# Delta chunk order and a shared first norm in a four-stage transformer kernel

## The chip, the cores and the metric

The kernel runs on one core of a Trainium2 chip. The metric is device time in microseconds (us) of one launch. A core has engines that run programs of their own and meet through semaphores: TensorE (PE, matmuls and transposes), VectorE (DVE), ScalarE (ACT), GpSimd (POOL), and SyncE (SP), which issues the transfers.

## The reference

The input x is 8 sequences of 512 tokens by 512 values. Four stages are applied one after another, each between two layer norms and with a residual:

```python
x = x + _layernorm(_L0_attn_ref(_layernorm(x)))   # gated delta rule, 6 heads of 64
x = x + _layernorm(_L0_ffn_ref(_layernorm(x)))    # ternary weights, hidden 2048
x = x + _layernorm(_L1_attn_ref(_layernorm(x)))   # rope, causal softmax, 16 heads
x = x + _layernorm(_L1_ffn_ref(_layernorm(x)))    # FP4 weights, SwiGLU, hidden 1408
...
def step(S, inputs):                              # the delta rule, one token
    S = S * exp(g_t)
    kv = einsum('bhk,bhkv->bhv', k_t, S)
    u = b_t * (v_t - kv)
    S = S + einsum('bhk,bhv->bhkv', k_t, u)
    o_t = einsum('bhk,bhkv->bhv', q_t * scale, S)
```

## The kernel before

Each stage is a function with a loop over the 8 sequences (a trip for each) in a block of its own. Between two blocks stand a barrier of all engines and a clearing of the stage's semaphores. Matrices are mostly cut into a high and a low half-precision part, and a product is then three matmuls.

**The layer norm ahead of a stage** is `LayerNormFront`. DVE takes statistics (L169) and scales the tokens (L196); POOL takes the root (`rstd`); PE transposes by 16 matmuls (L219); ACT writes the high part of four tiles (`cut_hi`, L226) and DVE the low part (`cut_lo`, L231). Each stage has its own norm object with its own buffers. In the ternary, the rope and the FP4 stage the norm of sequence i+1 is made inside trip i; the norm of sequence 0 is made at the start of the stage's main block, ahead of the trips, and the last trip makes none.

**The delta stage** (`delta_attention`, names da_) works on a sequence in four chunks of 128 tokens. Trip i does the recurrence over the four chunks of sequence i, and in the same chunk intervals makes for sequence i+1 (`nxt`) what its next trip needs. PE's order in a chunk interval is: `state_products` (L731), `first_products` of nxt (L631), `turn_values` (transposes of nxt's values and keys into the banks that are named da_b), `solve` (L742), `last_products` (L631), `outputs` (L753 for the state, L757 for the output), then `differences` (L623) of the chunk that follows:

```python
def differences(i, c):
    wait(pe, ev["rg_ready"], i, c + 1)
    if c >= 1:
        wait(pe, ev["vn_ready"], i, c)
        wait(pe, ev["kd_ready"], i, c)
```

DVE's order is: `right_side` (L1291 twice, L1295, da_rhs), `decay_state` (L1298, da_t), six lower blocks of nxt (L1224, da_NL), `new_state` (L1303, da_S), `output` (L1307, da_o), scaled values (L1246, da_vn) and scaled keys (L1250, da_kd) of nxt, which read what `turn_values` wrote, six attention blocks of nxt (L1224, da_AT), and a sum of squares (L1143). In chunk 0 a key decay (L1217) stands ahead of the values, and the residual of sequence i-1 is added (`post_add`); in chunk 1 the norm of sequence i+2 is applied (`normalise`, L196, in trips 0 to 5). At a trip's start PE makes four groups of norm transposes (L219), the last of which wait for vn, kd and AT of the last chunk.

**The ternary stage** (`ternary_ffn`, tf_) begins with a preparation block (tq_): 16 weight tiles come by transfers into tq_stage, ACT takes magnitudes (L1534) and signs (L1537), PE sums them by groups (L1548), DVE makes scales (L1557) and rounds. Ahead of these transfers SP copies the delta stage's result, `mixed`, to x (L2682). The main block follows.

**The rope stage** (`rope_attention`, ra_) starts with small transfers (biases, tables, mask matrices), casts on POOL (L2179) and clearings; its projections (L1916 to L1918) are evacuated by DVE with the bias (L2194), then table products on DVE and POOL (L2141). **The FP4 stage** (`fp4_ffn`, fp_) decodes its weights inside the first trip; four tiles (`BEFORE_TRIP`) are decoded on DVE ahead of the trips, two before and two between the norm's low cuts. Each tile waits for its words and scales (fp_scl).

## Time and profile before

| what | us |
| --- | --- |
| median of three runs (3654.89 to 3669.61) | 3655.13 |
| the profiled execution, its own time | 3663.52 |
| its span in the trace | 3661.5 |
| PE busy | 3142.4 (86%) |
| DVE busy | 2140.9 (58%) |
| ACT busy | 1131.5 (31%) |
| POOL busy | 924.7 (25%) |
| granted TensorE clock, mean | 0.916 |

A busy PE is not one at full speed: its clock has two levels, 1.2 and 2.4 GHz, and the granted clock of a stretch (1.00 is 2.4 GHz throughout) says how they mix. A row of windows gives a stretch and its length, the busy time of PE, PE's weight loads, DVE, ACT and POOL with their instructions (x), the granted clock, the DMA engines' busy share and GB/s. A row of the timeline gives start, duration, engine, line and operation, and shows in brackets how long the engine stood idle before the instruction and what released it. Over the span the four stages lie one after another: delta to 1320 us, the ternary preparation to 1390 and its main block to 1931, rope to 2906, FP4 to the end.

### The profile page before, as it was taken

The numbers are of one execution on the slowest core, as the hardware profiler recorded it, in microseconds if no ns is written. First come the engines' busy times: TensorE is split into PE (matmuls) and PEld (weight loads), VectorE is DVE, ScalarE is ACT, GpSimd is POOL, SyncE is SP. The second block draws the span as 40 slices with busy tenths as digits, with TensorE's granted clock in tenths as the row PEclk, the third lists the DMA queues.
The fourth block names the chain that finished last, engine by engine and source line by source line (L and its number), as shares of the span: only waits on it lengthen the run. The fifth ranks groups of instructions, "written<-read, shape, count | busy, mean of one in ns | idle before, by whom it ended". The sixth has DMA issues, their size and how long they took to land. (4 is left out here: it accounts for less than half of the span.)

```text
span 3661.5 us, 70723 instructions
## 1 busy us (share of the span) xinstructions
PE 3142.4 (86%) x28567; PEld 1791.7 (49%) x28608; DVE 2140.9 (58%) x4148; ACT 1131.5 (31%) x2102; POOL 924.7 (25%) x716
## 2 busy tenths in 40 slices
PE   4799999899998726999996888888888689999998
PEld 2567767677676602444443434444444234444443
DVE  4555645656545268888887666766677563233322
ACT  3134232332331133333332344333433232122221
POOL 0111211312112014677772111111111051111111
PEclk9899889999898557999998999999999799999999
DMA  2000110101000033000000000000000140000000
GB/s 86 13 13 2 36 36 3 36 2 36 24 2 25 24 126 115 1 0 0 0 1 21 1 2 1 1 1 1 1 1 1 31 113 12 11 11 11 11 12 23
DMA packets 40853, 78.02 MB, mean 21 GB/s; under 512 B 4104, under 2 KB 8968, under 8 KB 40584
## 3 DMA queue, kind: packets, MB, share of 16 engines
q1 hardware_dynamic: 40584, 74.06, 6.3%
q8 instruction: 215, 3.52, 0.4%
q14 instruction: 54, 0.44, 0.0%
HBM read 57.27 MB, written 16.78 MB: 20 GB/s over the span
## 5 line engine op out<-in xcount | busy, mean ns | idle before, releaser
L2608 DVE SCALAR_TENSOR_TENSOR fp_h<-fp_up,fp_silu 128x512 f32<-128x512 f32 x88 | 60.8, 691 | 397.0 <-PE fp_up L2491 201.4
L2109 ACT ACTIVATE ra_prob<-ra_t 128x512 f32<-128x512 f32 (+3 forms) x512 | 196.7, 438 | 163.4 <-PE ra_t L1988 159.5
L2220 DVE TENSOR_REDUCE ra_mx<-ra_s 128x1 f32<-128x128 f32 x448 | 194.2, 475 | 86.4 <-PE ra_s L1963 82.6
L2564 POOL TENSOR_TENSOR fp_h_lo<-fp_h,fp_h_hi 128x512 f16<-128x512 f32 x88 | 107.8, 1224 | 517.4 <-ACT fp_h_hi L2540 517.4
L1186 DVE SCALAR_TENSOR_TENSOR da_acc<-da_b,da_taps,da_acc 128x511 f32<-128x511 f32 (+2 forms) x216 | 160.3, 744 | 113.4 <-ACT da_acc L905 107.7
L1609 PE MATMUL tf_y<-tf_w,tf_h_lo 128*128 128x512 bf16 x512 | 194.6, 380 | 12.9 <-DVE tf_h_lo L1731 11.6
L1608 PE MATMUL tf_y<-tf_w,tf_h_hi 128*128 128x512 bf16 x472 | 179.8, 381 | 24.0 <-DVE tf_h_lo L1731 23.9
L1686 POOL TENSOR_TENSOR tf_sq<-tf_h 128x512 f32<-128x512 f32 x120 | 178.2, 1485 | 84.3 <-DVE tf_h L1726 83.1
L1629 PE MATMUL tf_z<-tf_xT_hi,tf_w 128*128 128x512 f16 x512 | 195.9, 383 | 1.4 <-DVE tf_xT_lo L231 1.4
L1630 PE MATMUL tf_z<-tf_xT_lo,tf_w 128*128 128x512 f16 x512 | 195.6, 382 | 0.0
L1691 POOL TENSOR_TENSOR tf_total<-tf_total,tf_sq 128x512 f32<-128x512 f32 x120 | 170.2, 1418 | 9.4
L1726 DVE TENSOR_TENSOR tf_h<-tf_relu 128x512 f32<-128x512 f32 x128 | 136.5, 1067 | 52.9 <-ACT tf_relu L1657 49.9
L1657 ACT ACTIVATE tf_relu<-tf_z 128x512 f32<-128x512 f32 x128 | 76.4, 597 | 292.2 <-PE tf_z L1630 278.2
L2003 PE MATMUL ra_at<-ra_prob,ra_val 128*32 128x512 f32 (+3 forms) x1024 | 165.1, 468 | 0.0
L2006 PE MATMUL ra_den<-ra_prob,ra_tally 128*32 128x512 f32 (+3 forms) x1024 | 165.1, 468 | 0.0
L1960 PE MATMUL ra_s<-ra_kT,ra_qT 64*128 64x128 f16 x448 | 76.3, 337 | 95.3 <-DVE ra_mx L2220 89.7
L2489 PE MATMUL fp_gate<-fp_xT_hi,fp_w_hi 128*128 128x512 f16 x352 | 136.6, 388 | 19.9 <-ACT fp_silu L2536 15.6
L700 PE MATMUL da_b<-da_X,da_PB 64*64 64x32 f32 x2304 | 149.5, 228 | 0.2
L702 PE MATMUL da_b<-da_PB,da_X 64*64 64x32 f32 x2304 | 149.0, 228 | 0.0
L1916 PE MATMUL ra_t<-rw_w_hi,ra_xT_hi 128*128 128x512 f16 x384 | 145.8, 380 | 1.5 <-DVE ra_xT_lo L231 1.4
L1917 PE MATMUL ra_t<-rw_w_lo,ra_xT_hi 128*128 128x512 f16 x384 | 145.5, 379 | 0.0
L1918 PE MATMUL ra_t<-rw_w_hi,ra_xT_lo 128*128 128x512 f16 x384 | 145.5, 379 | 0.0
(387 smaller groups left out, 8204.7 us busy)
## 6 DMA issues: line engine op xcount, KB each, us to landing
fp_words<-fp_words SPq DMA_DIRECT2D x33, 256.0 KB
da_x_in<-x SPq DMA_DIRECT2D x8, 1024.0 KB, 5.5
da_x_res<-x SPq DMA_DIRECT2D x8, 1024.0 KB, 5.5
mixed<-da_x_res SPq DMA_DIRECT2D x8, 1024.0 KB, 4.3
io_x<-mixed SPq DMA_DIRECT2D x8, 1024.0 KB, 13.5
out<-io_x SPq DMA_DIRECT2D x8, 1024.0 KB, 4.3
fp_scl<-fp_scales SPq DMA_DIRECT2D x33, 128.0 KB
tq_stage<-W_fc_T SPq DMA_DIRECT2D x16, 256.0 KB, 5.2
```

Source lines behind the costliest of these rows:

```text
L700: pe.matmul(bank[r, q * 32:(q + 1) * 32], PB[r, g, q, :], sides(X[:, m:m + 1, :], n, 1)[r, 0], start=True, stop=True)
L1186: dve.scalar_tensor_tensor(out=ac, in0=B[bank][:, 0:T - back], scalar=taps[:, n, TAPS - 1 - back:TAPS - back], in1=ac, op0=ALU.mult, op1=A ...
L1608: pe.matmul(y_ps[t][:, :], hh[:, n % 2, tok], w2[:, n, :], start=(n == 0), stop=False)
L1609: mm = pe.matmul(y_ps[t][:, :], hl[:, n % 2, tok], w2[:, n, :], start=False, stop=(n == HC0 - 1))
L1629: pe.matmul(z_ps[n % 2][:, :], w1[:, k, hid], ln.hi[:, k, :], start=(k == 0), stop=False)
L1630: mm = pe.matmul(z_ps[n % 2][:, :], w1[:, k, hid], ln.lo[:, k, :], start=False, stop=(k == KC - 1))
L1686: pool.tensor_tensor(total[:, :] if n == 0 else sq[:, :], h[:, n % 2, :], h[:, n % 2, :], ALU.mult).then_inc(ev["sq_ready"].sem, 1)
L1691: pool.tensor_tensor(total[:, :], total[:, :], sq[:, :], ALU.add).then_inc(ev["total_ready"].sem, 1)
L2003: pe.matmul(at_ps[a_ * HD:(a_ + 1) * HD, k * P:T], val[:, k, 2 * j + e, :], wedge(j, e, k), start=(k == 0), stop=(k == TT - 1))
L2006: mm = pe.matmul(den_ps[b * HD:(b + 1) * HD, k * P:T], tally[:, g, :], wedge(j, e, k), start=(g == 0 and k == 0), stop=(g == QUADS - 1 and ...
L2109: act.activation(wedge(j, e, k), t_ps[step(j, k, e) % RING][:, k * P:T], ACT.Exp, scale=SCORE_SCALE).then_inc(ev["exp_done"].sem, 1)
L2220: dve.reduce_max(mx[:, j % 2, t, e:e + 1], banks[e][:, 0:(t + 1) * P], AX).then_inc(ev["mx_ready"].sem, 1)
```

## The change

Two things change. In the delta stage DVE's order inside a chunk interval becomes: right side, state decay, four lower blocks, (key decay in chunk 0), scaled values, two lower blocks, new state, scaled keys, output, attention blocks. A wait for DVE's own right side is added ahead of the scaled values, which overwrite a buffer that it reads.

And the three later stages get norm objects that share one set of buffers (`NormBuffers`, names io_). A stage is handed its own norm and that of the stage after it, and `following` picks in a trip whose norm is made: that of the next sequence, or in the last trip the next stage's first. The ternary stage's own first norm is made in its preparation block, at the head of each engine's program there; the norm at the start of the three main blocks, and `BEFORE_TRIP`, are gone.

```diff
 # delta_attention, DVE, chunk loop of a trip
-                        lower_blocks(nxt, c)
+                        lower_blocks(nxt, c, range(NG - 1))
+                        if c == 0:
+                            key_decay(nxt, chain)
+                        wait(dve, ev["rhs_ready"], i, c + 1)
+                        scaled_values(nxt, c)
+                        lower_blocks(nxt, c, (NG - 1,))
                     if c + 1 < TT:
                         new_state(i, c)
+                    if not last:
+                        scaled_keys(nxt, c)
                     output(i, c)
                     if not last:
-                        if c == 0:
-                            key_decay(nxt, chain)
-                        scaled_values(nxt, c)
-                        scaled_keys(nxt, c)
                         attention_blocks(nxt, c)
...
 # ternary_ffn, preparation block: POOL, ACT, PE, DVE, each ahead of its own work
+                ln.rstd(pool, 0)
...
+                ln.hi_cut.open(act)
+                ln.cut_hi(act, 0)
...
+                ln.turned.open(pe)
+                ln.transposes(pe, 0)
...
+                dve.wait_ge(x_first, 16)
+                ln.normalise(dve, 0)
+                ln.cut_lo(dve, 0)
...
 # ternary_ffn and rope_attention: whose norm a trip makes
+        def following(i, last):
+            return (nxt, 0) if last else (ln, i + 1)
...
-                if not last:
-                    ln.cut_hi(act, i + 1)
+                norm, n = following(i, last)
+                norm.cut_hi(act, n)
...
 # the norm ahead of the trips: out of all three main blocks
-            ln.transposes(pe, 0)
...
-            ln.cut_hi(act, 0)
...
-            ln.normalise(dve, 0)
-            ln.cut_lo(dve, 0)
...
 # the kernel's top
+        shared = NormBuffers(s)
+        def front(prefix, **kind):
+            return LayerNormFront(Scope(nc, ctx, prefix), x_sb, consts[0], consts[3], banks=[], buffers=shared, **kind)
+        tf_ln, ra_ln, fp_ln = front("tn"), front("rn", rms=RMS_EPS), front("fn", order=by_nibble)
```

The first place is DVE in the delta stage, chunk 2 of a trip that prepares a next sequence. Before, from the right side to the sum of squares:

```order
L1295 TENSOR_TENSOR da_rhs<-da_vn,da_decayed 128x384
L1298 TENSOR_TENSOR da_t<-da_S,da_et 128x192
L1224 SCALAR_TENSOR_TENSOR da_NL<-da_E,da_ncj,da_b 128x128 x6
L1303 TENSOR_TENSOR da_S<-da_t,da_recur 128x192
L1307 TENSOR_TENSOR da_o<-da_decayed,da_qs 128x384
L1246 TENSOR_TENSOR da_vn<-da_b,da_nk 128x384
L1250 TENSOR_TENSOR da_kd<-da_b,da_kdc 128x384
L1224 SCALAR_TENSOR_TENSOR da_AT<-da_E,da_cj,da_b 128x128 x6
L1143 TENSOR_REDUCE da_ms<-da_sq 128x6
```

The same place in the changed kernel (its lines are a few numbers further down):

```order
L1298 TENSOR_TENSOR da_rhs<-da_vn,da_decayed 128x384
L1301 TENSOR_TENSOR da_t<-da_S,da_et 128x192
L1228 SCALAR_TENSOR_TENSOR da_NL<-da_E,da_ncj,da_b 128x128 x4
L1249 TENSOR_TENSOR da_vn<-da_b,da_nk 128x384
L1228 SCALAR_TENSOR_TENSOR da_NL<-da_E,da_ncj,da_b 128x128 x2
L1306 TENSOR_TENSOR da_S<-da_t,da_recur 128x192
L1253 TENSOR_TENSOR da_kd<-da_b,da_kdc 128x384
L1310 TENSOR_TENSOR da_o<-da_decayed,da_qs 128x384
L1228 SCALAR_TENSOR_TENSOR da_AT<-da_E,da_cj,da_b 128x128 x6
L1147 TENSOR_REDUCE da_ms<-da_sq 128x6
```

The values went from behind the output to between the fourth and the fifth lower block, the keys from behind them to ahead of the output.

The second place is PE at the boundary from the ternary to the rope stage. Before, from the ternary stage's last sums on:

```order
L1617 MATMUL tf_ms<-const_ones_col,tf_total 128x1 x4
L1756 UNCONDITIONAL_BRANCH
L1910 UNCONDITIONAL_BRANCH
L219 MATMUL ra_s<-const_ident,ra_ln_x 128x128 x8
L219 MATMUL ra_tp<-const_ident,ra_ln_x 128x128 x4
L219 MATMUL ra_s<-const_ident,ra_ln_x 128x128 x4
L1916 MATMUL ra_t<-rw_w_hi,ra_xT_hi 128x512
L1917 MATMUL ra_t<-rw_w_lo,ra_xT_hi 128x512
L1918 MATMUL ra_t<-rw_w_hi,ra_xT_lo 128x512
```

In the changed kernel the same stretch is this:

```order
L1638 MATMUL tf_ms<-const_ones_col,tf_total 128x1 x4
L1773 UNCONDITIONAL_BRANCH
L1930 UNCONDITIONAL_BRANCH
L1936 MATMUL ra_t<-rw_w_hi,io_xT_hi 128x512
L1937 MATMUL ra_t<-rw_w_lo,io_xT_hi 128x512
L1938 MATMUL ra_t<-rw_w_hi,io_xT_lo 128x512
```

The 16 transposes are gone from the start of the rope stage; they stand in two groups of 8 among the last down projections (tf_y) of the ternary stage's last trip.

The third place is ACT at the start of the ternary preparation. Before:

```order
L1415 UNCONDITIONAL_BRANCH
L1526 UNCONDITIONAL_BRANCH
L1534 ACTIVATE tq_w_abs<-tq_stage 128x1024
L1537 ACTIVATE tq_w_sign<-tq_stage 128x1024
```

And in the changed kernel:

```order
L1421 UNCONDITIONAL_BRANCH
L1534 UNCONDITIONAL_BRANCH
L230 ACTIVATE io_xT_hi<-tq_tp 128x512 x4
L1544 ACTIVATE tq_w_abs<-tq_stage 128x1024
L1547 ACTIVATE tq_w_sign<-tq_stage 128x1024
```

Four high cuts of the norm now stand ahead of the first tile's magnitudes.

## Rows read from the trace of the kernel before

**Rows 1.** The page: granted clock in 40 slices of the span, in tenths.

```profile
PEclk9899889999898557999998999999999799999999
```

**Rows 2.** Windows: the delta stage.

```profile
0.00:1320.00 1320.00, 1128.05 (x15424) 847.27 (x15424) 701.85 (x1606) 381.23 (x668) 229.69 (x168) 0.88 0.07 24
```

**Rows 3.** Windows of four delta chunk intervals, the second with the norm (L196).

```profile
1118.91:1130.11 11.20, 9.33 (x98) 7.18 (x97) 7.25 (x22) 1.36 (x3) 2.30 (x2) 1.00 0.40 146
678.34:690.98 12.64, 9.95 (x102) 7.56 (x100) 10.14 (x26) 1.43 (x3) 2.61 (x2) 1.00 0.41 134
690.98:706.09 15.11, 12.63 (x92) 9.33 (x93) 7.34 (x21) 1.47 (x3) 0.83 (x1) 0.66 0.19 67
528.63:546.06 17.43, 15.76 (x102) 11.43 (x99) 9.19 (x26) 1.48 (x3) 2.30 (x2) 0.58 0.31 95
```

**Rows 4.** Windows: sum over three chunk intervals in each of seven trips.

```profile
sum 281.08, PE 238.16 PEld 176.50 DVE 182.70 ACT 38.99 POOL 42.84; mean PE 34.02 PEld 25.21 DVE 26.10 ACT 5.57 POOL 6.12
```

**Rows 5.** Timeline of a chunk 2 in the delta stage (DVE and PE).

```profile
698.29 0.56 DVE L1307 TENSOR_TENSOR da_o<-da_decayed,da_qs 128x384 f32<-128x384 f32 x1 [2.39 <-PE da_qs L757]
...
699.23 0.55 DVE L1250 TENSOR_TENSOR da_kd<-da_b,da_kdc 128x384 f32<-128x384 f32 x1
699.70 1.63 DVE L1224 SCALAR_TENSOR_TENSOR da_AT<-da_E,da_cj,da_b 128x128 f32<-128x128 f32 x6
...
699.93 0.48 PE L623 MATMUL da_b<-da_future,const_ident 128*128 128x384 bf16 x1 [1.67 <-DVE da_kd L1250]
```

**Rows 6.** Timeline: the first right-side instruction of chunk 1 and of chunk 2.

```profile
677.28 0.56 DVE L1291 TENSOR_TENSOR da_decayed<-da_recur,da_eg 128x384 f32<-128x384 f32 x1 [0.66 <-PE da_qs L731]
...
689.94 0.54 DVE L1291 TENSOR_TENSOR da_decayed<-da_recur,da_eg 128x384 f32<-128x384 f32 x1
```

**Rows 7.** The tile of scaled keys: who waited for it, us in all, times.

```profile
  PE da_b L623: 46.0, 24
```

**Rows 8.** Timeline: the last norm transposes at a delta trip's end.

```profile
713.89 0.66 PE L219 MATMUL da_b<-const_ident,da_ln_x 128*128 128x128 f32 x4 [0.89 <-DVE da_AT L1224]
```

**Rows 9.** Timeline: the start of the ternary preparation on SP, ACT and DVE.

```profile
1319.87 0.37 SPq L2682 DMA_DIRECT2D io_x<-mixed  x1
...
1327.42 1.06 ACT L1534 ACTIVATE tq_w_abs<-tq_stage 128x1024 bf16<-128x1024 f32 x1 [19.99 <-DMA tq_stage<-W_fc_T]
...
1329.67 1.22 DVE L1557 TENSOR_SCALAR tq_scale<-tq_gsum 128x1024 bf16<-128x1024 f32 x1 [15.31 <-PE tq_gsum L1548]
```

**Rows 10.** Transfers there: tile, queue, count, KB, median us from issue to landing.

```profile
io_x<-mixed SPq DMA_DIRECT2D x1, 1024.0 KB, 5.3
```

**Rows 11.** Windows: the first norm of the ternary stage's main block.

```profile
1390.64:1402.93 12.29, 3.91 (x16) 3.00 (x16) 7.77 (x18) 2.39 (x4) 1.01 (x1) 0.50 0.89 342
```

**Rows 12.** Windows: a regular and the last trip of the ternary stage.

```profile
1796.51:1860.95 64.44, 59.15 (x276) 26.78 (x280) 54.58 (x70) 23.99 (x41) 47.18 (x33) 1.00 0.00 0
1860.95:1921.28 60.33, 56.75 (x259) 25.28 (x262) 48.38 (x52) 22.39 (x38) 46.12 (x32) 1.00 0.00 1
```

**Rows 13.** Timeline: the rope stage's start on DVE, POOL and PE.

```profile
1931.75 2.47 DVE L169 BATCH_NORM_STATS2 ra_ln_stats<-io_x 128x6 f32<-128x512 f32 x4 [1.02 <-PEq L134]
...
1940.74 0.41 POOL L2179 CAST ra_eye<-ra_at_lo 128x256 bf16<-128x256 f32 x1
...
1944.34 0.39 PE L1916 MATMUL ra_t<-rw_w_hi,ra_xT_hi 128*128 128x512 f16 x1 [1.42 <-DVE ra_xT_lo L231]
...
1948.11 0.87 POOL L2141 TENSOR_TENSOR ra_prob<-ra_prob,ra_table 128x256 f32<-128x256 f32 x1 [6.97 <-DVE ra_prob L2194]
```

**Rows 14.** Windows: a regular and the last pair loop of the rope stage.

```profile
2685.08:2755.70 70.62, 55.03 (x707) 27.56 (x704) 46.34 (x112) 31.75 (x79) 6.49 (x6) 0.90 0.01 1
2802.09:2873.17 71.08, 55.89 (x690) 26.57 (x686) 39.24 (x94) 29.67 (x75) 5.08 (x4) 0.86 0.01 2
```

**Rows 15.** The FP4 stage's start: DVE's wait for scales (us, times, longest).

```profile
DVE fp_moved L2428 <- DMA fp_scl<-fp_scales: 27.0, 24, 2.9
```

**Rows 16.** Timeline: the FP4 stage's first matmul.

```profile
2923.35 0.61 PE L2489 MATMUL fp_gate<-fp_xT_hi,fp_w_hi 128*128 128x512 f16 x1 [4.29 <-DVE fp_xT_lo L231]
```

More of the change, by code:

```diff
@@ L154, in __init__ @@
         self.lo = s.sb("xT_lo", [P, KC, T], F16)
-        if banks is None:
-            self.tp = s.ps("tp")
-            banks = [self.tp] + ([spare] if spare else [])
+class LayerNormFront:
+    def __init__(self, s, x_sb, ident, half, rms=None, order=None, banks=None, x_at=None, buffers=None):
+        self.x_at = x_at or (lambda i, t: x_tile(x_sb, i, t))
+        self.s, self.x_sb, self.ident, self.half, self.rms, self.order = s, x_sb, ident, half, rms, order
+        b = buffers or NormBuffers(s)
+        self.stats, self.counts, self.mv, self.ve, self.rs = b.stats, b.counts, b.mv, b.ve, b.rs
+        self.xln, self.hi, self.lo = b.xln, b.hi, b.lo
         self.banks = banks
@@ L1499, in dst @@
                 return w2[:, 2 * n:2 * n + 2, :].rearrange("p n f -> p (n f)")
+            ln.banks = [z.ps(f"tp{k}", (P, 512)) for k in range(2)]
             block = prep.enter_context(nc.Block())
@@ L1675, in trip @@
                 for n in range(HC0):
-                    if n == AHEAD + TT + 1 and not last:
-                        ln.rstd(pool, i + 1)
+                    if n == AHEAD + TT + 1:
+                        norm, m = following(i, last)
+                        norm.rstd(pool, m)
                     if n == TT + 1 and not first:
@@ L1714, in trip @@
                 behind = [] if first else post_steps(i - 1)
-                ahead = [] if last else ln.steps(dve, i + 1)
+                norm, m = following(i, last)
+                ahead = norm.steps(dve, m)
+                if last:
+                    dve.wait_ge(ln.turned.sem, ln.turned.upto(i))
                 if not first:
@@ L1736, in trip @@
                 assert not ahead and not behind
-                if not last:
-                    ln.cut_lo(dve, i + 1)
+                norm.cut_lo(dve, m)
                 dve.wait_ge(ev["ms_done"].sem, ev["ms_done"].upto(i))
@@ L2018, in trip @@
             def trip(i, first, last):
+                norm, m = following(i, last)
                 for n in range(TT + 1, NKQ + V_FIRST):
@@ L2041, in trip @@
                         weigh(i, j - 1)
-                    if j == PAIRS - 2 and not last:
+                    if j == PAIRS - 2:
                         wait(pe, ev["mx_ready"], i)
-                        ln.transposes(pe, i + 1, range(0, 2))
-                    if j == PAIRS - 1 and not last:
+                        norm.transposes(pe, m, range(0, 2))
+                    if j == PAIRS - 1:
                         wait(pe, ev["qm_ready"], i)
-                        ln.transposes(pe, i + 1, range(2, KC))
+                        norm.transposes(pe, m, range(2, KC))
                 weigh(i, PAIRS - 1)
+                norm.wait_parts(pe, m)
                 if not last:
                     wait(pe, ev["exp_done"], i)
-                    ln.wait_parts(pe, i + 1)
                     project(i + 1, 0)
@@ L2096, in trip @@
             def trip(i, first, last):
+                norm, m = following(i, last)
                 for n in range(TT, NKQ):
@@ L2113, in trip @@
                         copy_out(i, j // 2 - 1)
-                    if j == PAIRS - 2 and not last:
-                        ln.cut_hi(act, i + 1, range(0, 2))
-                    if j == PAIRS - 1 and not last:
-                        ln.cut_hi(act, i + 1, range(2, KC))
+                    if j == PAIRS - 2:
+                        norm.cut_hi(act, m, range(0, 2))
+                    if j == PAIRS - 1:
+                        norm.cut_hi(act, m, range(2, KC))
                 copy_out(i, QUADS - 1)
@@ L2284, in residual @@
                                       ALU.subtract, ALU.mult).then_inc(ev["ln_out"].sem, 1)
-                between = behind[TT + 1:] + [lambda t=t: residual(t) for t in range(TT)] + ([] if last else ln.steps(dve, i + 1))
+                norm, m = following(i, last)
+                between = behind[TT + 1:] + [lambda t=t: residual(t) for t in range(TT)] + norm.steps(dve, m)
+                if last:
+                    dve.wait_ge(ln.turned.sem, ln.turned.upto(i))
                 for j in range(PAIRS - PAIR_LEAD):
@@ L2293, in trip @@
                 assert not between
-                if not last:
-                    ln.cut_lo(dve, i + 1)
+                norm.cut_lo(dve, m)
                 wait(dve, ev["o_ready"], i)
@@ L2454, in fp4_ffn @@
         g_ps, u_ps = s.ps("gate"), s.ps("up")
-        ln = LayerNormFront(s, x_sb, ident, half, order=by_nibble, spare=g_ps)
+        tp = s.ps("tp")
+        ln.banks = [tp, g_ps]
         y_ps = [s.ps(f"y{k}") for k in range(TT)]
```

98 lines of the change are left out of this document (38 added, 60 removed).

## The prediction

> **What bounds the kernel now.** I read the page first, for where the tensor engine's clock falls; then the stretches of the delta stage, because the change rewrites its chunk loop; then the timeline of single chunks; last the boundaries between the stages.
>
> The page's clock line [rows 1] has its long run below 9 in the first third of the span, the delta stage, and short dips at the stage boundaries. The delta stage takes 1320 us, in which TensorE (PE) is busy 1128 and VectorE (DVE) 702, at a granted clock of 0.88 [rows 2]. So the stage is a chain that runs mostly through PE, with DVE in it, and what PE waits for counts. The reader is to see in [rows 3] what one chunk costs: from one chunk's right side to the next, 11.20 us at a clock of 1.00, 12.64 with the sequence-norm of two sequences ahead inside it, 15.11 at 0.66 and 17.43 at 0.58. The seven trips that prepare a next sequence spend 281.08 us in their three chunk intervals each, PE busy for 238.16 of them [rows 4]: a mean of 281.08/21 = 13.38.
>
> Inside a chunk [rows 5] DVE idles 2.39 us until PE's outputs (L757), adds them (o), then makes the next sequence's scaled values (vn) and keys (kd), then its attention blocks (AT). PE, done with the outputs, has `differences` next in its program, which overwrites the banks that vn and kd read, and sits 1.67 us until kd is through. [Rows 7] sum this wait: 46.0 us over 24 times, three of them before the loop; a mean of 1.92. That is the stall the new order is about.
>
> **The change part by part, delta.** vn and kd move ahead of o. vn now stands between the fourth and fifth lower block, where DVE waits for PE's last products, and kd behind the new state, inside the 2.39 us in which DVE waits for the outputs. Both banks are then free when PE ends its outputs, and the 1.67 goes. No instruction is added: vn and kd cost what they cost, 0.94 us for the two by their starts [rows 5], now beside PE's work. If that cover were gone, the 0.94 would stand on the path as now.
>
> What comes late next differs by chunk, because DVE has its own path.
> - Chunk 0 to 1: DVE idles only 0.66 us ahead of the next right side [rows 6], since the residual add of the sequence before stands in this interval. PE can gain what DVE's path loses plus that slack: 0.94 + 0.66 = 1.60, or with the moved key decay up to the mean wait of 1.92. I take 1.75.
> - Chunk 1 to 2: four norm instructions stand here and DVE goes into the next right side with no idle time [rows 6]. The gain is what leaves DVE's path, 0.94. Trip 6 has no such norm; I give it 1.67.
> - Chunk 2 to 3: the whole 1.67.
> - Trip end: PE's last transposes wait 0.89 for AT [rows 8], and AT starts two instructions sooner: 0.89.
>
> Six trips give 6 x (1.75 + 0.94 + 1.67 + 0.89) = 31.5, the seventh 1.75 + 1.67 + 1.67 + 0.89 = 5.98: together -37.5 us. The lower bound is DVE's path alone, 0.94 at each of the 28 places: -26. The lower blocks of the fifth and sixth matrix start one vn (0.47) later, and the new state behind them; that costs nothing while PE is in its outputs, which end 2.39 us of DVE idleness later. AT ends about 0.5 + 1.6 us behind the outputs [rows 5], and PE reads its release only after two broadcast products and the state products, so I cost that at nothing too.
>
> Does the clock change with the gaps? The same chunk at 0.66 takes 15.11 and at 1.00 11.20 [rows 3], so this is worth as much as the whole edit. Nothing in these rows says what decides: the 0.58 interval has PE busy 15.76 of 17.43, a larger share than the 1.00 ones. I keep the clock mix as it is, and put the ends in the rivals. The Trainium skill, "TensorE: Matmul & The Clock Gate", section "HAM oscillation — how this bites in real kernels", says that gaps between groups of matmuls send the clock back to the low level, so that fewer gaps should keep it up; by that rule the time would be nearer to rival B's than to mine. The trace bears it out only in part, as the 0.58 interval has fewer gaps than the 1.00 ones.
>
> **The ternary stage's start.** Its first norm leaves the main block, where it took 12.29 us at the low clock with nothing beside it [rows 11]: -12.3. It goes in front of the weight preparation, ahead of the tile loop on DVE, ScalarE (ACT) and PE. Today ACT's first magnitudes start at 1327.42, when the first weights land, and DVE's first scales at 1329.67 [rows 9], 2.25 later. The copy of x is issued at 1319.87 [rows 9] and takes 5.3 to land [rows 10]: 1325.2. The norm up to ACT's last cut takes about 11.6 (12.29 less one DVE cut of 0.7), so ACT is free at 1336.8 and the first scales come at 1339.0, 9.3 later. DVE runs the tiles one behind another after that, so the whole preparation shifts: +9.3. Net -3.0. The bounds are -12.3 (if the tile loop had that slack) and 0 (if the norm takes as long plus its waits).
>
> **The last trips.** The ternary stage's last trip now makes a norm for the attention stage: a regular trip takes 64.44, the last one without a norm 60.33 [rows 12]: +4.1. The attention stage's like trip takes 70.62 with a norm and 71.08 without [rows 14], since DVE and ACT have room there: 0, at most +0.5.
>
> **The attention stage's start.** Today DVE begins its statistics at 1931.75 and PE its first projection at 1944.34 [rows 13], 12.6 us, a gap that goes. But the clock was up by then, behind the norm's transposes: that first 128x512 matmul lasted 0.39 and the first one of the FP4 stage 0.61 [rows 13, 16]. Twelve matmuls to the first evacuation thus cost 12 x 0.22 = 2.6 more. The first table product on GpSimd stands at 1948.11, and it needs casts that end at 1941.15 [rows 13]: so no more than 7.0 of gain at that first product, with later ones catching up since they come at PE's pace. I take -9.5, between -7.0 and -10.0. The same page of the Trainium skill, section "What's actually happening", has the low clock as the state that an engine falls back to without work; it speaks against this part of the change, and the two first matmuls agree with it.
>
> **The FP4 stage's start.** Its norm goes too, but the first trip waits for its weights: DVE's decode waits 27.0 us, 24 times, on the scales' transfers [rows 15], and the decoding of the first tiles, which lay between the norm's cuts, still stands ahead of the first matmul at 2923.35 [rows 16]. 0, at best -0.5.
>
> **The sum.** -37.5 - 12.3 + 9.3 + 4.1 - 9.5 = -45.9. The profiled execution took 3663.5 us, 8.4 above the median of 3655.13, and the three runs lie from 3654.89 to 3669.61; so 3617.6 on that execution and 3609 on the median. A difference under 0.5%, 18.3 us, is about what a measurement here can't tell from no change.
>
> **The rivals.**
> A, the forecast: the waits go, the clock mix stays. 3609, own range 3598 to 3621.
> B: the closed gaps also raise the clock. If all 21 intervals ran as at 1.00, (11.20 + 11.20 + 12.64)/3 = 11.68 each, that is 245.3 against 281.08: up to 35.8 more. I price half of it, -18: 3591. For it speaks that two of the intervals shown already run so; against it, that nothing in [rows 3] ties the level to the gaps.
> C: DVE becomes the bound in all chunks. Then only the 26 of its path is won: 3655.1 - 26 - 8.4 = 3621. For it speaks the absent idle time in chunk 1 [rows 6].
> D: the delta order changes nothing, because PE then waits at its first products for AT instead of at `differences`. Only -8.4 is left: 3647. Against it speaks the order on PE, with both broadcasts and all state products ahead of that wait.
> E, the other side: PE without its pauses is held at the low clock in every chunk, as in the 17.43 interval. 37.5 less the trip ends is 1.49 per interval, so 21 x (17.43 - 1.49) = 334.7 against 281.08, +53.7; with -6.2 from the trip ends and -8.4 it ends +39 at 3694. It decides against the change once the mean interval after, which A puts at 13.38 - 1.49 = 11.9, is above 13.38 + 14.6/21 = 14.1; slower by 0.5% it is from 14.95. For it speaks that the interval with the smallest share of gaps is the slowest; against it, that regular trips of the ternary stage hold 1.00 with PE busy 59.15 of 64.44 [rows 12].
>
> **How the numbers follow.** A 0.50, B 0.22, C 0.12, D 0.08, E 0.05, and 0.03 for what is none of these. The time is A's, 3609. From 3580 to 3637 the range holds A, C and most of B, about 0.8; its low end is B with four fifths of its clock gain, its high end the case of a lost boundary term on top of C. Faster by over 0.5% (under 3636.9) are A, B, C, 0.85 with a share of the rest; within it D and some of the rest, 0.10; slower E, 0.05.
>
> **What would show it.** In the profile after, PE's wait for kd should be only the three times before the loop, about 9 us; DVE's idle time ahead of o should shrink by about a kd, and that ahead of the last lower blocks by a vn. The mean chunk interval should be near 11.9. The first scales of the preparation should come some 9 us later relative to x's copy, the ternary stage's first projection about 3 us earlier relative to it, its last trip should take 64. PE's first attention projection should stand within 1 us of the stage's start, at 0.6 us a matmul. The FP4 stage should be as long as now. Wrong would make the forecast: a granted clock in the chunk stretches far from the stage's present 0.88, a new wait of PE on AT, or a ternary preparation that shifts by more than the norm it takes in.

## The result and the profile after

The changed kernel takes 3644.19 us (median of 20 runs, 3626.84 to 3660.06). The kernel before, run beside it, takes 3668.74 (20 runs, 3654.89 to 3690.12); the three runs that the prediction was made from lay in the lower half of that. The ratio is 0.9933 with an interval of 0.9918 to 0.9948: 24.6 us faster, where 45.9 were forecast. The time lies above the range of 3580 to 3637. On the three runs' median of 3655.13 the ratio would make 3630.6, inside the range, so 13.6 us of the distance to 3609 are the base and some 21 the change: the gain is a little over half of the forecast one. The two profiled executions show the same gain, 3661.5 against 3636.4, a difference of 25.1, so they can be laid beside each other.

The first view is the list of waits in the delta stage: who waited for what, us in all, times, the longest. Before, for the two waits that matter:

```profile
PE da_b L623 <- DVE da_kd L1250: 46.0, 24, 3.2
...
PE da_recur L742 <- DVE da_rhs L1295: 19.6, 23, 5.6
```

The same two in the changed kernel:

```profile
PE da_recur L746 <- DVE da_rhs L1298: 42.0, 28, 5.5
...
PE da_b L627 <- DVE da_kd L1253: 10.8, 3, 3.6
```

The wait that the new order is about has gone from all 21 places and is left only at the three where the loop has not begun. But PE's wait for the next right side, ahead of `solve`, grew from 19.6 to 42.0: of 35.2 us, 22.4 came back as a wait at the next place at which PE needs VectorE.

The windows of the chunk intervals say where. Each row sums one chunk's interval over the seven trips; first before, chunk 0, 1 and 2:

```profile
sum 93.48, PE 79.00 PEld 58.66 DVE 66.48 ACT 18.74 POOL 20.15; mean PE 11.29 PEld 8.38 DVE 9.50 ACT 2.68 POOL 2.88
...
sum 93.68, PE 79.33 PEld 58.98 DVE 65.19 ACT 10.05 POOL 16.90; mean PE 11.33 PEld 8.43 DVE 9.31 ACT 1.44 POOL 2.41
...
sum 93.92, PE 79.82 PEld 58.85 DVE 51.03 ACT 10.20 POOL 5.79; mean PE 11.40 PEld 8.41 DVE 7.29 ACT 1.46 POOL 0.83
```

and in the changed kernel:

```profile
sum 82.57, PE 67.40 PEld 51.57 DVE 71.76 ACT 18.34 POOL 16.08; mean PE 9.63 PEld 7.37 DVE 10.25 ACT 2.62 POOL 2.30
...
sum 97.37, PE 87.33 PEld 67.83 DVE 68.40 ACT 10.27 POOL 16.59; mean PE 12.48 PEld 9.69 DVE 9.77 ACT 1.47 POOL 2.37
...
sum 82.92, PE 77.72 PEld 60.19 DVE 51.31 ACT 9.74 POOL 5.79; mean PE 11.10 PEld 8.60 DVE 7.33 ACT 1.39 POOL 0.83
```

Chunk 0 and chunk 2 gained 10.9 and 11.0. Chunk 1, the one with the norm in it, lost 3.7, and PE's busy time rose there from 79.3 to 87.3 for the same matmuls: the clock. In chunk 0 it is the other way round: PE's idle time (the sum less its busy time) did not shrink, 14.5 before and 15.2 now, and the gain is all busy time, 79.0 to 67.4. The mean granted clock over the 21 intervals is 0.82 in both kernels; it rose from 0.80 to 0.96 in chunk 0 and fell from 0.84 to 0.74 in chunk 1 and from 0.80 to 0.77 in chunk 2. The sum over the 21 intervals is 262.86 against 281.08 [rows 4]: 18.2 less. One trip as it stands three times in the trace, chunk 0 to 2 (the granted clock is the third number from the end):

```profile
659.71:671.81 12.10, 9.24 (x96) 7.13 (x96) 10.72 (x26) 2.65 (x4) 2.30 (x2) 1.00 0.05 17
671.81:686.90 15.09, 13.64 (x96) 10.68 (x96) 10.23 (x25) 1.47 (x3) 2.42 (x2) 0.66 0.42 132
686.90:699.41 12.51, 11.69 (x92) 9.05 (x93) 7.35 (x21) 1.38 (x3) 0.83 (x1) 0.73 0.21 79
```

Chunk 0 runs at full clock, with PE busy 9.24 of 12.10 and VectorE 10.72: VectorE bounds it more than PE does. Its timeline, at its end and into chunk 1:

```profile
666.57 1.47 POOL L1067 TENSOR_TENSOR da_rg<-da_mats,da_g 128x768 f32<-128x768 f32 x1 [0.20 <-PE da_b L628]
666.92 3.46 DVE L285 TENSOR_TENSOR da_x_res<-da_x_res,da_ln_x 128x512 f32<-128x512 f32 x4
...
670.77 0.54 DVE L1294 TENSOR_TENSOR da_decayed<-da_recur,da_eg 128x384 f32<-128x384 f32 x1
...
672.62 1.51 PE L746 MATMUL da_recur<-da_rhs,da_X 64*64 64x64 f32 x12 [2.44 <-DVE da_rhs L1298]
```

The four residual adds (`post_add`) stand between the attention blocks and the next right side. VectorE has no idle time left there (before, 0.66 [rows 6]), and PE waits 2.44 us. What the clock does around this pause:

```profile
671.00:672.00 1.00, 0.00 (x0) 0.00 (x0) 0.97 (x3) 0.00 (x0) 0.00 (x0) 1.00 0.70 262
672.00:673.00 1.00, 0.38 (x4) 0.41 (x5) 1.00 (x4) 0.00 (x0) 0.00 (x0) 0.60 1.02 381
673.00:682.00 9.00, 9.00 (x55) 7.21 (x54) 4.17 (x14) 0.49 (x1) 0.83 (x1) 0.50 0.49 162
682.00:683.00 1.00, 1.00 (x5) 0.42 (x4) 1.00 (x4) 0.41 (x1) 0.00 (x0) 0.78 0.08 16
```

PE does nothing from 671 to 672, and from 673 to 682 the granted clock is 0.50, the 1.2 GHz level, for nine microseconds in which PE never stops.

The boundaries, by the starts of the same instructions in both traces: from the issue of x's copy to the ternary stage's first projection 83.06 before, 80.25 now; from there to the rope stage's first projection 541.41 and 532.97; from that to the first transfer of FP4 words 962.58 and 974.37; from there to the end 754.59 and 754.04. So the rope stage became 11.8 us longer behind its first projection. In it a stretch from a trip's reciprocal to its first maximum, and the pair loop before that, in the kernel before:

```profile
2284.67:2331.12 46.45, 44.50 (x252) 21.70 (x250) 36.07 (x67) 12.56 (x21) 11.57 (x11) 1.00 0.01 1
2214.40:2284.67 70.27, 54.28 (x707) 27.25 (x704) 46.34 (x113) 31.75 (x80) 6.50 (x6) 0.93 0.01 1
```

and in the changed one:

```profile
2252.32:2299.81 47.49, 44.90 (x252) 21.61 (x250) 35.78 (x67) 12.61 (x21) 11.58 (x11) 1.00 0.01 2
2180.40:2252.32 71.92, 56.44 (x707) 27.98 (x704) 46.35 (x112) 31.75 (x79) 6.51 (x6) 0.88 0.01 1
```

The first kind is longer in each of the five looped trips (232.64 to 237.14 in all) at the same clock; the pair loops of trips 1 to 6, of which three ran at 0.90 to 0.93 before, now all run at 0.88 (427.4 to 432.1). In the first kind VectorE stands still at the first instruction of a trip:

```profile
2284.47 0.17 DVE L2285 TENSOR_SCALAR ra_ve<-io_ln_mv 128x4 f32<-128x4 f32 x1 [3.13 <-issue]
```

"issue" means that nothing the profile shows held it. The list of waits has it five times, once in each looped trip:

```profile
DVE ra_ve L2285 <- issue: 15.4, 5, 3.3
```

In the kernel before, that instruction waits 0.46 us, for VectorE's own result, and this row does not exist. The instruction code that is loaded in the rope stage points to a reason; before, then after (queue, packets, MB, share):

```profile
q14 instruction: 10, 0.08, 0.0%
```

```profile
q14 instruction: 34, 0.28, 0.1%
```

### The profile page after: what moved, and what is told of

Same layout as the page of the kernel before. It is cut to its first block and busy times, and to the rows that moved or that the text cites. A ratio compares the mean times of both kernels' runs of the same rounds, so it can differ in the third digit from the quotient of the medians.

```text
span 3636.4 us, 70836 instructions
## 1 busy us (share of the span) xinstructions
PE 3136.3 (86%) x28608; PEld 1789.6 (49%) x28608; DVE 2145.2 (59%) x4148; ACT 1129.8 (31%) x2102; POOL 920.0 (25%) x716
## 5 line engine op out<-in xcount | busy, mean ns | idle before, releaser
L1629 PE MATMUL tf_y<-tf_w,tf_h_hi 128*128 128x512 bf16 x512 | 195.3, 381 | 32.7 <-DVE tf_h_lo L1752 32.5
L1650 PE MATMUL tf_z<-io_xT_hi,tf_w 128*128 128x512 f16 x512 | 195.6, 382 | 9.9 <-PEq L1487 9.9
L1651 PE MATMUL tf_z<-io_xT_lo,tf_w 128*128 128x512 f16 x512 | 195.4, 382 | 0.0
L2509 PE MATMUL fp_gate<-io_xT_hi,fp_w_hi 128*128 128x512 f16 x352 | 135.3, 384 | 45.1 <-POOL fp_w_lo L2433 24.0
L1936 PE MATMUL ra_t<-rw_w_hi,io_xT_hi 128*128 128x512 f16 x384 | 146.5, 382 | 11.3 <-PEq L134 11.1
L1937 PE MATMUL ra_t<-rw_w_lo,io_xT_hi 128*128 128x512 f16 x384 | 146.2, 381 | 0.0
L1938 PE MATMUL ra_t<-rw_w_hi,io_xT_lo 128*128 128x512 f16 x384 | 146.0, 380 | 0.0
```

What stands on the lines that cost most here:

```text
L1629: pe.matmul(y_ps[t][:, :], hh[:, n % 2, tok], w2[:, n, :], start=(n == 0), stop=False)
L1650: pe.matmul(z_ps[n % 2][:, :], w1[:, k, hid], ln.hi[:, k, :], start=(k == 0), stop=False)
L1651: mm = pe.matmul(z_ps[n % 2][:, :], w1[:, k, hid], ln.lo[:, k, :], start=False, stop=(k == KC - 1))
L2509: pe.matmul(out[:, :], hi, ln.hi[:, k, :], start=(k == 0), stop=False)
```

## The experiments

Two theories stood at the start. First, in the delta chunks: the pause that VectorE's long steps make at the ends of chunk 0 (the residual add) and chunk 1 (the norm) stays, and the low clock follows it. Second, in the rope stage: VectorE's loop code has moved by 41 instructions, all of them waits that were added ahead of it (39 by the new order, 2 by the norms; the expectation below says 39), and is loaded anew in each trip. The rivals: the clock falls there whatever VectorE does, and the rope stage is slower because of the moved norm. Each kernel was timed beside the kernel before; ratios are to that.

**Code place** (code_shift): the changed kernel with VectorE's rope loop 32 instructions further down.

```diff
+        idle = s.sb("idle", [P, 64], F32)
...
             post.y_read.open(dve)
+            for m in range(32):
+                dve.memset(idle[:, m:m + 1], 0.0)
             dve.wait_ge(bias_in, 64)
```

> The changed kernel with 32 memsets of one column each put ahead of VectorE's rope loop, where VectorE waits 8.34 us for tables; nothing else differs. Theory (code place): in the changed kernel the first VectorE instruction of each of the five looped rope trips waits 2.95 to 3.29 us for nothing but its issue, and the stage loads instruction code 35 times against 11 before, because the loop's code moved by 39 instructions and came to lie over one block of code more; moved by another 32 it lies over one block less. Then these five waits go, the stretch from a trip's reciprocal to its first maximum falls from 47.4 to 46.4 us, and the kernel is 5 us (these waits' share on the path) to 10 us (with the pair loops' clock as before) faster than the changed one: 3634 to 3639 where the changed one has 3644. Rival (the moved norm or the shared buffers make the rope trips slower): the stretch stays at 47.4 and the time at 3644.

Measured: 3632.64 us, 0.9895 (0.9862 to 0.9927), against the changed kernel's 0.9933: 14 us by the ratios, where 5 to 10 were expected. The two intervals overlap at their ends, but the trace is plain: no wait for issue at that instruction, 960.84 us from the first rope projection to the FP4 words where the changed kernel took 974.37, the looped stretches back at 46.44 to 46.66, the pair loops again partly at 0.90 to 0.97. Code loads in the rope stage:

```profile
q14 instruction: 10, 0.08, 0.0%
```

The norm is where the change put it, so the rival falls. The Trainium skill, "Runtime: NRT & Kernel Launch", section "Instruction fetch mechanics", says that most engines hold two blocks of 16 KiB of code, 256 instructions each, and TensorE more, and that a branch to code outside of them waits until it is fetched. By the built programs VectorE's rope loop runs from instruction 2235 to 2552 before, 2276 to 2593 in the changed kernel and 2308 to 2625 here; with blocks of 256 these are two blocks, three, and two. The trace agrees in which of the kernels wait.

**The delta order alone** (delta_alone): the kernel before with the first hunk of the diff above.

> The kernel before with VectorE's new chunk order alone, the norms as before. Theory: the delta stage ends 25 us earlier, as in the changed kernel, and the rope loop, whose VectorE code lies at the same place as in the changed kernel, again waits some 3 us for its issue in each looped trip, so 5 to 10 us are given back: 15 to 20 us faster than before. Rival (the rope stage's loss belongs to the shared norm): no such waits, 25 us faster than before.

Measured: 3653.80 us, 0.9960 (0.9930 to 0.9991), 15 us by the ratio. The interval, 3 to 26 us, holds the rival's 25 too; the waits decide. They are there without any shared norm:

```profile
DVE ra_ve L2268 <- issue: 15.4, 5, 3.2
```

**The shared norms alone** (norm_alone): the changed kernel with the chunk loop of before.

```diff
-                        lower_blocks(nxt, c, range(NG - 1))
...
-                        scaled_values(nxt, c)
-                        lower_blocks(nxt, c, (NG - 1,))
+                        lower_blocks(nxt, c)
                     if c + 1 < TT:
                         new_state(i, c)
-                    if not last:
-                        scaled_keys(nxt, c)
                     output(i, c)
                     if not last:
+                        if c == 0:
+                            key_decay(nxt, chain)
+                        scaled_values(nxt, c)
+                        scaled_keys(nxt, c)
```

> The changed kernel with VectorE's old chunk order, so the shared norms alone. Theory: the three stage boundaries give what they gave in the changed kernel (2.8 at the ternary stage's start, 8.4 from there to the first rope projection, 2.8 of it given back by cold matmuls): 8 us faster than before, and no waits for issue in the rope trips, as the code of the loop lies 2 instructions from where it lay before. Rival (the shared norm slows the rope trips): 1 us slower to 1 us faster than before, with the reciprocal-to-maximum stretch at 47.4 us.

Measured: 3659.05 us, 0.9973 (0.9946 to 1.0000), 10 us by the ratio. The time is near what the theory said, though its interval of 0 to 20 us does not part it from the rival, and one of the theory's signs is wrong: the waits are there, and longer.

```profile
DVE ra_ve L2283 <- issue: 20.6, 5, 4.3
```

The loop lies at 2237 to 2554, two instructions from where it lay before. So the kernel before sat at the very edge of fitting, and two added instructions are enough. By the count in blocks of 256 it should still fit, by six instructions; the measurement decides, and the edge lies between 2552 and 2554. If six or seven instructions that are not in these counts stood ahead of the program, blocks of 256 would give the right answer for all the kernels here; that is worked out, not shown. The looped stretches from reciprocal to first maximum take 243.5 in all, but the pair loops of trips 1 to 6 run at 0.90 to 0.93 and take 424.3, less than in the kernel before. So the code waits lengthen the first kind, and that they also lower the clock of the pair loops is not shown.

The traces so far also tell how far single executions of the same delta code lie apart. With the old order the 21 intervals take 281.1 in the kernel before and 287.4 in norm_alone; with the new one 262.9 in the changed kernel, 262.8 in code_shift and 274.0 in delta_alone. Chunk 0 takes less with the new order in all three (82.7, 82.7 and 87.5, for 93.5 and 98.1), chunk 1 in none (97.4, 97.4 and 94.1, for 93.7 and 92.1).

**Dealing out the long steps** (spread): the changed kernel, with one residual add and one norm instruction in each chunk, at places where VectorE waits for PE.

```diff
                         scaled_values(nxt, c)
+                    if not first:
+                        if c == 0:
+                            residual_loaded(prv)
+                        adds[c]()
+                    if not last:
                         lower_blocks(nxt, c, (NG - 1,))
...
                         scaled_keys(nxt, c)
+                    if ahead:
+                        if not first:
+                            wait(dve, post.x_done, prv, c + 1)
+                        ln.apply(dve, at(i, 2), c)
                     output(i, c)
...
-                    if not first and c == 0:
-                        post_add(prv)
-                    if ahead and c == 1:
-                        normalise(at(i, 2))
```

> The changed kernel with the residual add (four instructions in chunk 0) and the norm (four in chunk 1) dealt out one per chunk: the add ahead of the last two lower blocks, the norm ahead of the output, both places where VectorE waits for TensorE. Theory (VectorE's path bounds the first two chunk intervals, and the pauses it makes are followed by the low clock): the intervals of chunk 0 fall from 12.1 to about 10, those of chunk 1 from 15.1 to 10 to 12, TensorE's waits of 2.44 and 1.33 for the right side shrink below 1, and the 21 intervals sum to about 230 us in place of 262.9: about 3612. Rival (the clock falls in these intervals whatever VectorE does): chunk 0 gains 1 us in seven trips, nothing else: 3637.

Measured: 3586.82 us, 0.9770 (0.9740 to 0.9800): 57 us under the changed kernel (60 by the ratios), almost twice the 32 that were expected. The 21 intervals sum to 209.59, PE's wait for the right side falls to 20.5 us, and a trip looks like this:

```profile
776.89:786.26 9.37, 8.37 (x90) 6.50 (x90) 8.49 (x24) 2.46 (x4) 2.30 (x2) 1.00 0.01 2
786.26:795.88 9.62, 9.39 (x98) 7.39 (x99) 8.31 (x23) 1.54 (x4) 2.29 (x2) 1.00 0.01 2
795.88:805.25 9.37, 9.18 (x98) 7.14 (x97) 8.31 (x24) 1.36 (x3) 0.83 (x1) 1.00 0.01 2
```

PE is busy for nearly the whole interval and at full clock. What low clock is left lies in chunk 0 of some trips: 76.94 us over the seven, against 66.85 and 65.80 for chunk 1 and 2.

**Work in the pause** (fill): VectorE untouched, PE given useless transposes in the pause of chunk 1.

```diff
-            def turn_values(i, c, par):
+            def turn_values(i, c, par, again=False):
                 wait(pe, ev["e_ready"], i, 2 * c + 2)
+                for _ in range(2 if again else 0):
+                    for k in range(GC):
+                        pe.transpose(B[0][:, toks(k)], v[:, k, toks(c)], ident[:, :])
+                        pe.transpose(B[1][:, toks(k)], qk[par][:, GC + k, toks(c)], ident[:, :])
...
-                        turn_values(nxt, c, 1 - par)
+                        turn_values(nxt, c, 1 - par, again=(c == 1))
```

> The changed kernel in which TensorE, in chunk 1 of each trip that prepares a sequence, makes the six transposes of values and keys three times instead of once (same data, same place), in the 2.44 us in which it waits for VectorE's right side; about 2.1 us of extra TensorE work, nothing removed. Theory (TensorE's pause brings the low clock that follows it): the interval of chunk 1, 15.09 us at 0.66 in three trips, runs at a granted clock of 0.9 or more and takes 11.7 to 12.5, though VectorE does what it did; chunk 0's stays at 12.1 to 12.6; the sum of the 21 falls by some 10 to 20 us. Rival (the clock falls by itself, or VectorE's path alone sets these intervals): chunk 1 stays at 0.66 to 0.76 and 14 to 15 us, or grows, and the kernel is not faster than the changed one.

Measured: 3634.44 us, 0.9917 (0.9892 to 0.9943); the gain over the changed kernel, 6 us by the ratios, lies within the noise, and the 21 chunk intervals give 6.9 us, less than expected. The windows of chunk 0, 1, 2 decide it all the same:

```profile
509.09:521.41 12.32, 11.59 (x113) 9.11 (x111) 10.72 (x26) 2.65 (x4) 2.29 (x2) 0.95 0.04 16
521.41:532.82 11.41, 9.18 (x96) 7.13 (x96) 9.84 (x25) 1.36 (x3) 2.29 (x2) 1.00 0.56 172
532.82:546.87 14.05, 13.23 (x92) 10.01 (x93) 7.35 (x22) 1.47 (x3) 0.82 (x1) 0.64 0.19 72
```

With PE at work in the pause ahead of it, chunk 1 keeps the full clock and takes 11.41 where it took 15.09, with more work on PE and the same on VectorE; its granted clock is 1.00 in all seven trips, where it was 0.66 to 0.76 in six of them. That this pause brings the low level is thereby shown. PE's wait for the right side is 1.14 us there, in place of 2.44. The pause at the end of chunk 1 was not filled (2.23 us), and now chunk 2 has the low clock (14.05 at 0.64, in the changed kernel 12.51 at 0.73), which eats much of the gain: over the seven trips chunk 1 gained 16.9 us, chunk 2 lost 6.1 and chunk 0 lost 4.0. Not every pause has this effect: the 11.20 interval of [rows 3] ran at 1.00 with PE idle for 1.87 us of it. The prediction cited the Trainium skill, "TensorE: Matmul & The Clock Gate", section "HAM oscillation — how this bites in real kernels", for the rule that gaps between groups of matmuls send the clock back to the low level. The rows of fill agree with it, the 11.20 interval does not.

**The norm alone dealt out** (norm_dealt).

```diff
+                    if ahead:
+                        for t in ((), (0, 1), (2,), (3,))[c]:
+                            if not first and t == 0:
+                                wait(dve, post.x_done, prv)
+                            ln.apply(dve, at(i, 2), t)
                     output(i, c)
...
-                    if ahead and c == 1:
-                        normalise(at(i, 2))
```

> The changed kernel with the norm alone dealt out (two instructions in chunk 1, one in 2 and 3, ahead of the output); the residual add stays in chunk 0. Theory (the pause at the end of chunk 0, which the residual add makes, brings the low clock of chunk 1): chunk 0 stays at 12.1 to 12.4, and chunk 1, though VectorE has 1.5 us less in it, stays at a clock below 0.8 and above 12.5 us; the kernel gains less than half of spread's 57 us. Rival (the norm's VectorE time in chunk 1 makes that interval long): chunk 1 falls to about 10 us at full clock and the kernel gains 35 us or more.

Measured: 3618.53 us, 0.9880 (0.9857 to 0.9903): 26 us under the changed kernel (19 by the ratios), less than half of spread's gain. Chunk 1 did not stay above 12.5 us everywhere; two trips, chunk 0 to 2 each:

```profile
501.83:514.20 12.37, 10.32 (x102) 7.98 (x100) 10.72 (x27) 2.65 (x4) 2.30 (x2) 0.97 0.05 16
514.20:528.79 14.59, 13.78 (x88) 10.80 (x90) 8.26 (x24) 1.47 (x3) 2.30 (x2) 0.57 0.38 132
...
647.50:661.60 14.10, 13.29 (x92) 10.12 (x93) 9.93 (x26) 2.65 (x4) 3.42 (x2) 0.64 0.07 28
661.60:670.97 9.37, 9.17 (x98) 7.13 (x97) 8.07 (x23) 1.43 (x3) 2.26 (x2) 1.00 0.56 187
```

Where chunk 0 runs fast, VectorE is late at its end, PE pauses, and chunk 1 is slow. Where chunk 0 runs at the low clock, PE is busy 13.29 of 14.10, does not pause, and chunk 1 takes 9.37. Both theories had one half of it: the pause decides, and without one the norm's time in chunk 1 was a part of the loss too.

**Dealt out, but in the old order** (spread_old_order): values and keys back behind the output.

```diff
-                        if c == 0:
-                            key_decay(nxt, chain)
-                        wait(dve, ev["rhs_ready"], i, c + 1)
-                        scaled_values(nxt, c)
...
-                    if not last:
-                        scaled_keys(nxt, c)
...
                     output(i, c)
                     if not last:
+                        if c == 0:
+                            key_decay(nxt, chain)
+                        scaled_values(nxt, c)
+                        scaled_keys(nxt, c)
```

> The shared norms and the dealt-out adds and norms, but the values and keys of the next sequence in their old place behind the output, so that TensorE's wait for the keys is back. Theory (the new order and the dealing out need each other: any pause of TensorE is followed by the low clock): the wait of 1.5 to 2 us is back at 21 places and with it the low clock, and the 21 intervals take 250 to 275 us against 210 in spread: 3630 to 3655. Rival (VectorE's long steps were the whole loss, the order matters little): only the waits come back, 21 x 1.67 = 35 us at most at full clock: 3605 to 3622.

Measured: 3667.36 us, 1.0007 (0.9990 to 1.0024), above the expected 3630 to 3655: nothing is left of the gain, that of the shared norms included. The wait for the keys is back,

```profile
PE da_b L627 <- DVE da_kd L1256: 47.6, 24, 3.6
```

and the 21 intervals take 263.93, as expected and as long as in the changed kernel. What made the time miss its range lies behind them: from chunk 3's right side to the next trip's first one the seven trips take 748.5 us in all, where they took 721.1 in the changed kernel and 726.9 in spread. Why is not shown. Neither the new order nor the dealing out does away with PE's pauses by itself; with both, the shared norms included, spread is 84 us faster than the kernel before.

**Both mends, and more of the same** (spread_shift, then spread_2 and spread_shift_2 as a pair, and more_dealt, in which the four scalings ahead of the adds are dealt out too):

```diff
                         lower_blocks(nxt, c, range(NG - 1))
+                    if not first:
+                        scales[c]()
...
-                if not first:
-                    post_normalise(prv)
```

> The dealt-out adds and norms (as in spread) and the 32 memsets ahead of VectorE's rope loop (as in code_shift) together. Theory (two separate losses, one in the delta chunks, one in the rope loop's code): the gains add, 57 and 11.5 us against the changed kernel: 3575 to 3578, with no waits for issue in the rope trips and the 21 chunk intervals at about 210 us. Rival (part of one gain is the other's, through the clock's phase): 3585 or more.

> The kernel of spread once more, beside spread_shift_2, to tell whether the two gains add. Theory (they do): 8 to 12 us slower than spread_shift_2. Rival (they do not): within 4 us of it.

> The kernel of spread_shift once more, beside spread_2. Theory (the gains add): 8 to 12 us faster than spread_2. Rival: within 4 us of it.

> As spread_shift, and also the four scalings of the sequence before's output (ahead of the chunks, where VectorE keeps TensorE waiting for the first right side) are dealt out one per chunk, ahead of the values. Theory (a pause ahead of chunk 0 brings the low clock of chunk 0, 14.4 us at 0.59 in five trips of spread_shift): the pause shortens by up to 1.9 us per trip and chunk 0 comes nearer to 9.4: 5 to 25 us faster than spread_shift. Rival (the chunks' room on VectorE, 8.3 us busy of 9.4, is used up, or TensorE waits for something else there): no faster, or slower by up to 10 us.

Measured: spread_shift 3584.47 us, 0.9766 (0.9740 to 0.9793), between the theory's 3575 to 3578 and the rival's 3585; spread_2 3591.45, 0.9795 (0.9758 to 0.9831); spread_shift_2 3585.08, 0.9781 (0.9748 to 0.9814), the pair 6.4 us apart, between the 8 to 12 of the theory and the 4 of the rival. The two runs of each, 12 times a kernel, differ by 4.5 us in the mean with a standard error of 3.3. The rope stage did get its 10.4 us back in spread_shift's trace (964.21 against 974.61), but the delta stage of single executions moves by as much: the 21 intervals took 223.34 there, 209.59 in spread, 199.94 in spread_shift_2. So that the two gains add in full is not shown; it stays open between 0 and 11. For the rope stage itself the traces agree: of the kernels with shared norms, the seven with the wait for issue take 970 to 975 us from the first rope projection to the FP4 words, the four with the memsets 960 to 964.

more_dealt: 3566.21 us, 0.9733 (0.9700 to 0.9765), the fastest here, 78 us under the changed kernel (73 by the ratios) and 19 under spread_shift_2, which ran beside it; 5 to 25 were expected. Its chunk 0 takes 9.4 to 10.7 us, where spread_shift's took 14.1 to 14.6 in five trips. That this is the reason is not shown: spread_shift_2, the same kernel as spread_shift, took 9.4 to 9.6 there in all seven trips and lost it behind the chunks, 744.2 us from chunk 3's right side to the next trip's first one against 723.9. What tells the kernels apart is the whole of the seven trips, from the first right side to that of the last trip: 927.6 us in more_dealt, 936.5 to 947.3 in the four traces of spread and spread_shift.

## Why the prediction was wrong, step by step

By the two traces 25.1 us came where 45.9 were forecast. Of the 20.8 that are missing, 12.4 belong to the delta stage and 9.0 to the rope stage's trips; the other terms came out 0.6 better.

- **The wait for the keys.** Right: gone from all 21 places, 10.8 us of 46.0 left, near the forecast 9. But 22.4 of the 35.2 came back as PE's wait for the right side.
- **Chunk 2 to 3,** "the whole 1.67": seven times that is 11.7; 11.0 measured. At full clock the interval went from 11.20 to 9.46, which is 1.74; that the sum fits too is in part luck, as the clock of the single trips moved both ways.
- **Chunk 0 to 1,** 1.75 each or 12.3: 10.9 measured, but by luck. The forecast took it from PE's idle time, which went from 14.5 to 15.2; what fell is PE's busy time, by 11.6, as the clock rose from 0.80 to 0.96. Of VectorE's path one part grew: the adds start sooner and now run beside GpSimd's da_rg, taking 3.46 us in place of 2.49 in each of six trips.
- **Chunk 1 to 2.** This is the step that failed: "the gain is what leaves DVE's path, 0.94", 7.3 us in all with the seventh trip. It lost 3.7. The step counted VectorE's time and kept "the clock mix as it is". At full clock its price was right, from 12.66 us to 11.68 or 0.98; but three of the seven chunks 1 ran at 1.00 before, and only one does now. In the kernel before chunk 0 ran at a mean clock of 0.80, and a slower PE leaves VectorE time for its long steps, as the slow chunk 0 of norm_dealt shows; now chunk 0 runs at 0.96, VectorE is late, PE pauses for 2.44 us, and the low level falls into chunk 1. The step was read from one fast interval: the 17.43 one of [rows 3] holds the norm as well, and there VectorE waits 1.15 us ahead of the next right side.
- **Trip ends.** Right where it was priced: from chunk 3's right side to the last transposes 8.85 us before (9.94 in one trip) and 7.92 now, 0.93 for 0.89, though the wait for AT itself stays (0.88), since PE comes sooner as well. The rest of the seven trips gave 10.0 in all where 6.2 were forecast; ahead of the first chunk 3.0 were lost. Both move as much between executions: from chunk 3's right side to the next trip's first one norm_alone, with the old order, takes 742.2 for the 731.2 of the kernel before, and the stretch ahead of the first chunk lies between 219 and 229 in the traces here. The delta stage as a whole: 25.1 for 37.5.
- **The ternary stage's start.** Right: 2.8 for 3.0. The first scales came 19.36 us after the issue of x's copy, 9.80 before: a shift of 9.6 for 9.3.
- **The last ternary trip and the rope stage's start.** 8.4 us to the first projection for 12.6 - 4.1 = 8.5, and 2.8 of it given back by the fifth evacuation, for 3.1 forecast.
- **The rope stage's trips,** "0, at most +0.5": wrong, by some 9 us. What was missing is no instruction of the change but the place of VectorE's loop in its code: 4.5 us in the five looped stretches. The other 4.7 are the lower clock of the pair loops, whose cause stays open.
- **The FP4 stage.** 0.6 gained from its first transfer to the end, 0 to 0.5 forecast.

The forecast named the clock as worth "as much as the whole edit" and gave it a rival (B) that the closed gaps raise it. The mechanism of B is what the runs bear out. But the change alone does not get there, since it closes one pause and opens another; with both closed (spread) chunk 1 and 2 run at 1.00 and the kernel takes 3586.8 us, and only more_dealt, at 3566.2, lies below the range's low end. C, VectorE as the bound in all chunks, is half of the truth: it is the bound in chunk 0, and in chunk 1 at full clock, but not in chunk 2.

## What to carry to other kernels

When a wait is taken away, ask which engine is late next and whether the engine that is freed will pause there; a pause of 2.44 us was followed here by nine at the low clock. Deal long steps of a helper engine out into its own idle places, and count the gain over the whole trip, since the low clock can move to another part of it. And look at where a loop lies in an engine's code: a few added instructions elsewhere can make it load its code in every trip.

## What the runs showed of the hardware that had not been expected

- The 32 added memsets that do nothing took away the waits for issue and 7 to 14 us of the rope stage, by moving a loop; the ratios, 0.9895 against 0.9933, point the same way, with intervals that overlap. Two instructions more ahead of the loop (norm_alone) cost waits of up to 4.3 us in each of five trips.
- TensorE with useless transposes in its pause takes 11.41 us for an interval that took 15.09 without them.
- A residual add on VectorE takes 0.68 us by itself and 1.65 where GpSimd was already at da_rg when it began, in all six trips of the changed kernel that have both. In the one place of the kernel before where da_rg began while an add ran, the add kept its 0.68. Shortest, median and longest are in ns:

```profile
L285 DVE TENSOR_TENSOR da_x_res<-da_x_res,da_ln_x x32: 676/679/1656, 373.4 to 1288.6; 128x512 f32<-128x512 f32 x32
```
